# A perceiver layer with routed experts: key products ahead of gate rows, an early first expert tile, and the mixing stage's first chain inside the last attention tile

### Which function is being tuned?

```python
x = x + xattn(layernorm(x), ctx, ctx, ...)    # x: 64 x 32 x 256, ctx: 64 x 257 x 256, 16 heads
# attention part: RWKV time mixing, then channel mixing
h = rmsnorm(layernorm(x), ln1_w); sh = shift(h)
k, v = mix(h, sh, time_mix_k) @ W_key, mix(h, sh, time_mix_v) @ W_value
r = sigmoid(mix(h, sh, time_mix_r) @ W_recept)
y = layernorm(x) + (r * wkv_scan(k, v, w, u)) @ W_out
h = rmsnorm(y, ln2_w); sh = shift(h)
k2 = square(relu(mix(h, sh, time_mix_k2) @ W_key2))       # 256 -> 1024
r2 = sigmoid(mix(h, sh, time_mix_r2) @ W_recept2)
x = x + y + r2 * (k2 @ W_value2)                          # 1024 -> 256
# experts: 8, two for each token
gate = softmax(layernorm(x) @ w_gate.T); top 2
x = x + sum over the two of gate_e * (gelu(xn @ W1[e] + b1[e]) @ W2[e] + b2[e])
```

### What does the change do?

1. In the last attention tile TensorE makes chunk 0's output rows (`wo(0)`) in unit 7; after the last probabilities VectorE adds them and takes the statistics (`front(0)`), GpSimd takes the root (`first_rs(0)`), ScalarE the normalized rows (`front_rows(0)`), and TensorE transposes them (`first_rows(0)`) ahead of the last two head selections. Chunk 1's output rows (`wo(1)`) stand between chunk 0's key, value and gate products. Two PSUM bank choices depend on the chunk.
2. In each mixing step the first three key products stand ahead of the channel mixing's gate rows and wait for the first two of four low halves alone; the gate rows move to banks 2 and 3. GpSimd takes all eight low halves of the squared keys ahead of the next chunk's root. In the step after the last chunk, the place counting of chunk 2 follows the end of channel mixing. Step 0 has the same order as the others.
3. The zeroed pads behind each expert's rows are gone: ScalarE writes `routed` once with copies of `ident`, one sixteenth in each attention tile. The first expert tile's load waits for as many chunks as it needs, a number that VectorE works out, and the second tile's transposes stand in the middle of the first tile's products. GpSimd splits the last expert's second weights after `back_ready`.

```diff
 # attention, last tile and tail
+        wo_banks = lambda c: {0: 4, 1: 6}.get(c, 0)
+        row_banks = lambda c: 4 if c < 2 else 0
...
 # GpSimd
             split_o(8 * NT - 2, BT - 1, 0)
+            first_rs_of(pool, own)(0)
             split_o(8 * NT - 1, BT - 1, 1)
...
 # ScalarE, in each unit n of a tile t
+                    if n == 5:
+                        s.dma_start(routed[bass.ds(t * FILL, FILL)].rearrange("(p n) d -> p (n d)", p=P).rearrange("p (n d) -> p n d", d=P),
+                                    ident.unsqueeze(1).to_broadcast([P, FILL * D // (P * P), P])).then_inc(region_filled, 16)
...
             pt_high(8 * NT - 1)
+            front_rows_of(act)(0)
             tile_out(NT)
...
 # VectorE
             pt_low(8 * NT - 1)
+            dve.wait_ge(xbo_ready, 8)
+            row_norms(dve, own)[1](0)
             mask_out(8 * NT - 1, 1)
...
 # TensorE
+                    if last and n == 7:
...
+                        wo(0)
...
             outputs(U - 1, BT - 1, 1, U)
+            first_rows(0)
             select_heads(U - 2, BT - 1, 0)
             select_heads(U - 1, BT - 1, 1)
...
 # mixing: TensorE
-            wo(0)
-            first_rows(0)
             for i in range(6):
+                if i == 4:
+                    pe.wait_ge(ao_evac, NT)
+                    wo(1)
                 kvr(0, i)
...
-                if nx:
+                if nx and s:
                     pe.wait_ge(kvr_out, 6 * (s + 1))
                     wo(s + 1)
...
-                if cm:
-                    pe.wait_ge(mix2_lo, c * 4 + 4)
-                    need(pe, val_in, 2 * c)
-                    rows_out(5, lambda i: [(lambda part, k=k: mix216[:, 1, k, part, P * i:P * (i + 1)], w(k, WR2, D)) for k in range(KC)], r2_ps)
-
                 def key(f):
-                    if 1 <= f < 3:
-                        pe.wait_ge(r2_out, c * 2 + 3 - f)
...
                 if cm:
+                    pe.wait_ge(mix2_lo, c * 4 + 2)
+                    need(pe, val_in, 2 * c)
                     for f in range(3):
                         key(f)
+                    pe.wait_ge(mix2_lo, c * 4 + 4)
+                    need(pe, x3_out, s - 1)
+                    rows_out(2, lambda i: [(lambda part, k=k: mix216[:, 1, k, part, P * i:P * (i + 1)], w(k, WR2, D)) for k in range(KC)], r2_ps)
...
-                    value_rows([0])
+                    value_rows([0, 1])
                 if nx:
                     first_rows(s + 1)
-                if s == 0:
-                    kvr(1, 0)
-                    kvr(1, 1)
                 if cm and s < NC:
-                    value_rows([1, 2])
+                    value_rows([2])
...
-                        if f == FC - 1:
-                            takers(r)
...
+                    takers(r)
                 if nx:
-                    for i in (range(2) if s else range(2, 4)):
+                    for i in range(2):
                         kvr(s + 1, i)
...
-                    for i in range(2 if s else 4, 6):
+                    for i in range(2, 6):
                         kvr(s + 1, i)
...
 # mixing: VectorE
-                    if s == 0:
-                        front_low(1)
                     wkv_ratio(s, 1)
-                if nx and s:
+                if nx:
                     front_low(s + 1)
...
                 if s >= NC:
                     gates(r)
+                if s > NC:
                     places(r)
...
+                if s == NC:
+                    places(r)
...
 # mixing: GpSimd
+                    if cm:
+                        k2_lo_of(range(3, FC))
                     if nx:
-                        if cm:
-                            k2_lo_of(range(3, 6))
                         first_rs(s + 1)
-                        if cm:
-                            k2_lo_of(range(6, FC))
...
+                    for a in range(NC - 1):
+                        pool.wait_ge(routed_sent[a], 2 * CT * 16)
+                        pool.sem_inc(chunks_in, 1)
                     scatter(NC - 1, 0)
                     scatter(NC - 1, 1)
+                    pool.wait_ge(back_ready, 1)
                     split_w2(NE - 1)
+                    pool.wait_ge(routed_sent[NC - 1], 2 * CT * 16)
+                    pool.sem_inc(chunks_in, 1)
...
 # experts: the DMA queue's program
-            sp.wait_ge(zeros_ready, 1)
-            sp.wait_ge(pad_ready, 1)
-            for e in range(NE):
-                at_row = sp.value_load(pad_at[0:1, e:e + 1], min_val=e * REG, max_val=e * REG + TOK)
-                sp.dma_start(routed[bass.ds(at_row, RT)].rearrange("(u p) d -> p u d", p=P), zeros.unsqueeze(1).to_broadcast([P, 2, D])).then_inc(pad_sent, 16)
-            for c in range(NC):
-                sp.wait_ge(routed_sent[c], 2 * CT * 16)
-            sp.wait_ge(pad_sent, NE * 16)
             sp.wait_ge(table_ready, 1)
...
+            chunks = sp.value_load(need_first[0:1, 0:1], min_val=1, max_val=NC)
+            wait_apart(sp, chunks_in, chunks)
             load(0, 0, 0)
+            load_b2(0, 0)
+            for c in range(NC):
+                sp.wait_ge(routed_sent[c], 2 * CT * 16)
             load(1, 0, 1)
-            load_b2(0, 0)
...
 # experts: VectorE, after the table
+            own.link(v.tensor_scalar(first_e, rc[:, R_BASE:R_BASE + NE], expert_f[:, 0:1], None, ALU.is_equal))
+            own.mark(v.tensor_copy(table[:, 1], first_f))
+            own.link(v.tensor_tensor(reach, reach, first_e.unsqueeze(1).to_broadcast([P, NC - 1, NE]), ALU.mult))
+            own.link(v.tensor_reduce(reach_e, reach, AX.X, ALU.add))
+            own.link(v.tensor_scalar(reach_e, reach_e, first_f[:, 0:1], float(RT), ALU.subtract, ALU.is_lt))
+            own.link(v.tensor_reduce(missing, reach_e, AX.X, ALU.add))
+            v.tensor_scalar(need_first, missing, 1.0, 1.0, ALU.mult, ALU.add).then_inc(table_ready, 1)
...
 # experts: TensorE
                 for f in range(FC):
+                    if first and f == FC // 2:
+                        transposes(1, 0, 1)
```

More of the change, by code:

```diff
@@ L235, in perceiver_layer @@
         ew = place("ew", at["shift3"], [2, KC])
-        st1 = place("st1", at["ew"], [CT, 6])
+        st2 = place("st2", at["ew"], [CT, 6])
+        mv2 = place("mv2", at["st2"], [CT, 2])
+        ve2 = place("ve2", at["mv2"], [CT])
+        rs2 = place("rs2", at["ve2"], [CT])
+        xl = place("xl", at["rs2"], [CT, D])
+        x3T = place("x3T", at["xl"], [KC, CN])
+        cmp1 = place("cmp1", at["x3T"], [CT, NE, NE])
+        cmp2 = place("cmp2", at["cmp1"], [CT, NE, NE])
+        ek = place("ek", at["cmp2"], [KC, CN])
+        eu = place("eu", at["ek"], [KC, CN])
+        vS = place("vS", at["eu"], [KC, CN])
+        hT16 = place("hT16", at["vS"], [KC, 2, CB, SQ + 1], F16)
+        hN = place("hN", at["hT16"], [CT, D])
+        st1 = place("st1", at["hN"], [CT, 6])
         mv1 = place("mv1", at["st1"], [CT, 2])
@@ L295, in tiles_of, with first_rs_of, first_rs @@
             return x_all[:, c * CT + i:c * CT + i + n]
+        def first_rs_of(pool, own):
+            g = nc.gpsimd
+            def first_rs(a):
+                pool.wait_ge(tm_var, a + 1)
+                own.link(g.tensor_tensor(rs1[:, a % 2], ve1[:, 0:2], neghalf[:, 0:2 * CT].rearrange("p (a b) -> p a b", a=2), ALU.pow))
+                g.tensor_tensor(shift1[:, a % 2], ve1[:, 2].unsqueeze(1).to_broadcast([P, 2, CT]), rs1[:, a % 2], ALU.mult).then_inc(tm_norm, 1)
+            return first_rs
         def rwkv_pool(pool, own):
             g = nc.gpsimd
+            first_rs = first_rs_of(pool, own)
             def minus(out, a, b):
@@ L307, in difference @@
                 return ins
[L309 to L312, removed]
             def load_w1(e):
@@ L453, in front_rows, with rwkv_scalar @@
                 ins.then_inc(hn_done, 1)
+            return front_rows
+        def rwkv_scalar(act):
+            a = nc.scalar
+            front_rows = front_rows_of(act)
+            a.activation(ew[:, 0], vec[:, TD], ACT.Exp).then_inc(c_ew, 1)
+            act.wait_ge(c_ew, 2)
+            a.activation(ew[:, 1], ew[:, 0], ACT.Exp).then_inc(c_ew, 1)
             def first_norm(c):
@@ L535, in step @@
                 if cm:
[L536 to L539, removed]
                     relu(0)
@@ L545, in step @@
                         square_hi(f - 1)
-                        if f == 3 and tm:
+                        if f == 3:
+                            for p in range(2):
+                                act.wait_ge(r2_ps, c * 2 + p + 1)
+                                a.activation(r2N[:, 2 * p:2 * p + 2], PS[:, 2 + p].rearrange("p (a n) -> p a n", a=2), ACT.Tanh,
+                                             scale=0.5 / WS).then_inc(r2_out, 1)
+                        if f == 4 and tm:
                             rw_high(0)
-                        if f == 4 and rt:
+                        if f == 5 and rt:
                             scores_out()
```

(92 more changed lines are left out.)

56 lines of the change are left out of this document (15 added, 41 removed).

### What did one profiled run look like?

One profiled execution on the slowest core, in us unless ns is written; L12 is line 12 of the kernel. 1 busy time (PEld: TensorE's weight loads), 2 busy tenths in 40 slices (PEclk: granted clock), 3 DMA queues, 4 the chain that ended last, 5 costly groups with the idle time before them and its releaser, 6 DMA issues.

```text
span 1146.3 us, 27522 instructions
## 1 busy us (share of the span) xinstructions
PE 953.2 (83%) x9069; PEld 719.6 (63%) x9070; DVE 706.8 (62%) x1428; ACT 555.1 (48%) x1186; POOL 738.1 (64%) x1033
## 2 busy tenths in 40 slices
PE   4655899999999999996758898884619999999994
PEld 3344677777777777774334555463417888888883
DVE  5423577777777777776468686955455656533343
ACT  0332466666666666662315564544406454544541
POOL 8489766666666666673317565577779999900495
PEclk9887799999999999997778898887959999999997
DMA  8000011111111111170000000210244454412325
GB/s 297 0 19 11 29 46 37 37 37 46 37 37 38 45 37 37 37 220 1 1 1 1 1 1 1 74 37 8 77 158 160 157 156 141 142 46 61 99 76 168
DMA packets 61466, 74.80 MB, mean 65 GB/s; under 512 B 4464, under 2 KB 54768, under 8 KB 61168
## 3 DMA queue, kind: packets, MB, share of 16 engines
q1 hardware_dynamic: 54000, 49.08, 14.1%
q0 software_dynamic: 7424, 25.17, 6.8%
HBM read 53.79 MB, written 20.45 MB: 65 GB/s over the span
## 4 chain that ended last, share of the span: by engine, by line
PE 61%; POOL 15%; DVE 10%; issue 6%; ACT 4%; DMA 1%; SPq 1%; POOLq 0%; DVEq 0%; ACTq 0%
PE PS L1277 8%; PE PS L1261 8%; PE PS L786 8%; PE PS L1759 6%; PE PS L1730 6%; PE PS L1747 6%; PE PS L1720 5%; PE PS L1774 4%; POOL arena L301 3%; POOL arena L1071 3%; PE PS L885 2%; PE PS L803 1%; PE PS L1778 1%; DVE arena L1647 1%; DVE arena L745 1%
## 5 line engine op out<-in xcount | busy, mean ns | idle before, releaser
L1532 ACT ACTIVATE arena<-PS 128x640 f16<-128x640 f32 x128 | 90.0, 703 | 185.2 <-PE PS L1778 185.2
L786 PE MATMUL PS<-arena 128*128 128x512 f16 (+1 forms) x768 | 151.8, 360 | 13.1 <-ACT arena L480 5.7
L1223 DVE TENSOR_TENSOR arena<-arena 128x1024 f16<-128x1024 f32 x46 | 97.1, 2122 | 104.5 <-ACT arena L1119 104.5
L1628 DVE SCALAR_TENSOR_TENSOR arena<-PS,arena 128x640 f16<-128x640 f32 x128 | 105.4, 823 | 75.4 <-ACT arena L1532 75.4
L1261 PE MATMUL PS<-arena 128*128 x1104 | 124.6, 273 | 10.9 <-issue 10.9
L786 PEld LDWEIGHTS PS<-arena 128*128 128x128 f16 x768 | 79.0, 104 | 79.9 <-ACT arena L480 7.2
L1277 PE MATMUL PS<-arena 128*128 128x256 f16 x1104 | 125.4, 274 | 0.7 <-DVE arena L1206 0.7
L301 POOL TENSOR_TENSOR arena<-arena 128x512 f16<-128x512 f32 (+1 forms) x64 | 85.7, 1356 | 61.9 <-ACT arena L501 28.9
L1261 PEld LDWEIGHTS PS<-arena 128*128 128x128 f16 x1104 | 105.9, 98 | 29.6 <-issue 16.9
L1657 DVE TENSOR_REDUCE arena<-PS 128x2 f32<-128x514 f32 x128 | 88.6, 692 | 56.0 <-PE PS L1747 56.0
L1277 PEld LDWEIGHTS PS<-arena 128*128 x1104 | 106.4, 98 | 16.5 <-issue 2.9
(11 more groups left out here) (233 smaller groups left out, 1876.8 us busy)
## 6 DMA issues: line engine op xcount, KB each, us to landing
arena<-in_ctx_t SPq DMA_DIRECT2D x64, 257.0 KB, 2.8
arena<-in_w POOLq DMA_DIRECT2D x16, 1024.0 KB, 6.0
returned<-arena SPq DMA_DIRECT2D x1, 5888.0 KB, 24.1
arena<-routed SPq DMA_DIRECT2D x23, 256.0 KB, 2.7
returned<-arena SPq DMA_DIRECT2D x23, 256.0 KB, 2.2
arena<-in_b SPq DMA_DIRECT2D x23, 128.0 KB, 3.0
arena<-in_w_all SPq DMA_DIRECT2D x1, 2312.0 KB, 12.2
arena<-in_x SPq DMA_DIRECT2D x4, 512.0 KB, 7.8
```

Of the source, the lines that this page charges most:

```text
L786: ins = te.matmul(out, lhs(a), rhs(b), start=n == 0, stop=n == last)
L1223: v.tensor_tensor(hid16[:, par, f, LO], gel[:, f], hid16[:, par, f, HI], ALU.subtract).then_inc(g_lo, 1)
L1628: v.scalar_tensor_tensor(PT[:, LO], PS[:, 6:8].rearrange("p a n -> p (a n)")[:, 0:5 * P], P_SCALE, PT[:, HI], ALU.mult, ALU.subtract).then ...
```

### How fast was the old version?

| | |
|---|---|
| measured time, median of 3 (lowest to highest) | 1148.35 us (1146.31 to 1150.42) |
| the profiled execution's own time | 1147.86 us |
| its span in the profile | 1146.3 us |
| TensorE busy | 953.2 us (83%) |
| GpSimd busy | 738.1 us (64%) |
| VectorE busy | 706.8 us (62%) |
| ScalarE busy | 555.1 us (48%) |
| chain that ended last | TensorE 61%, GpSimd 15%, VectorE 10%, issue 6%, ScalarE 4%, DMA 1% |

### What did the forecast say?

The prediction read a separate bound for each of three stages: attention's end into mixing, the mixing steps' wait for GpSimd, the first expert load. Terms 2.5 + 2 + 4 + 5 = 13.5 us, less about 0.5, gave 1135.0 us; range 1127.0 to 1144.0.

### Faster or slower?

Run time stayed within half a per cent, down by 0.45%.

The changed kernel takes 1142.86 us (median; 1142.13 to 1143.98) beside 1148.35 us before: a ratio of 0.9955, 95% interval 0.9941 to 0.9970. That is 5.5 us faster, where 13.4 us were forecast.

What follows compares the result with a forecast made beforehand.

Steps and rivals of the forecast that it cites:

- The front: End of attention into mixing: residual evacuation starts near 534.5 us, right after the last probabilities are split; first keys 2.5 us earlier.
- the second chunk's part: Second chunk's output product moves in between gate products, its low part no longer splitting VectorE's work: 2 us more.
- The mixing steps: Keys ahead of gate rows return half of TensorE's 12.9 us wait for GpSimd: 6 us, less 2 us for other waits.
- The experts' start: First expert tile: without zeroed pads its load starts near 850 us; 5 us if three chunks cover it, 2 us if four.
- The fills: Fills that ScalarE now issues during attention: about 0.5 us lost.
- The rival: Attention: sixteen fills delay context loads and ScalarE by 1.2 us per tile, 19 us in all, 1154 us; chance of slower 0.09.

### Why was the prediction only partly right?

**The main cause.** The change wins about 15 us in two places and gives 10 us of it back. (The mixing stage runs in six overlapped steps, 0 to 5; the key products, gate rows and value products are those of channel mixing.) By the start of the mixing stage's step 1 the kernel is 9.05 us ahead (615.97 to 606.92 us), and the experts' products start another 6.22 us sooner after the last routing; but the new order of the mixing steps costs 8.40 us in steps 1 to 4, and the first expert tile 1.85 us. That leaves the 5.0 us that the spans show. The proof is the kernel with the front and the early tile kept and the order of key products, gate rows, low halves and value rows put back: 1132.33 us, ratio 0.9844 to the kernel before, against 0.9955 for the whole change. What remained of the gain hangs on the early tile: with its load waiting for all four chunks the kernel took 1149.86 us, ratio 0.9997. The forecast's own terms add up to 13.0 us, which from 1148.35 us gives 1135.35 us and not the 1135.0 us that was written; that slip is small beside the term that failed.

**The front: right in kind, too small.** Forecast were 2.5 us by the first keys and 2 us by the second chunk. It was 4.37 us by the first keys (0.36 us of it already there at 512 us) and 4.68 us more over step 0, of which up to 1.8 us is luck: in the six kernels with this front step 0 took 57.6 to 59.4 us, the least in the changed kernel, beside 62.27 us before. So the larger miss is the second chunk's part, forecast at 2 us: its output products stand in among the first chunk's gate products and its low half behind VectorE's ratio. No run separates these moves from the new order of step 0, so which of them won the time is not shown. The first keys still wait, as was said, for the setup behind the last attention rows: the decay memset starts at 545.15 us and the low halves of the mixed rows at 547.98 us.

**The mixing steps: this step failed.** The prediction took half of TensorE's 12.9 us wait for GpSimd's low halves of the squared keys as a gain of 6 us, less 2 us, because keys ahead of the gate rows would start the chain one row product earlier and the next chunk's root would leave its middle: 4 us shorter. The steps got 8.40 us longer, and the wait fell by 1.3 us only, to 11.6 us. The root did leave the middle: the last low half that TensorE waits for in step 1 released it 24.0 us into the step, and 25.7 us with the two orders put back. But the wait was not a price of time: the fastest kernel, with the gate rows first, has 15.1 us of it. Four things, by size:
- The two orders that came with the keys, the root behind all eight low halves and a value row moved ahead of the transposes, cost 4 us in steps 1 and 2. TensorE then stands idle for 2.26 us right ahead of time mixing's 24 output products, and these run at a granted clock of 0.60, 4.4 us instead of 2.8 us. With only these two put back the kernel took 1140.6 us.
- In step 4, where the last chunk is in channel mixing, the gate rows lie in banks that the value products need, and their tanh stood behind the fourth relu: 2.18 us of wait. With the tanh one relu earlier step 4 fell from 40.68 to 38.33 us.
- The scores and the softmax exponent, one relu later, put the routing gates' operations in front of the end of channel mixing on VectorE: about 1.1 us. With the tanh, the scores and the exponent early and the two orders back, step 4 took 37.27 us and the kernel 1137.4 us.
- Keys first bring nothing to set against this in steps 1 and 2. The first relu starts 2.7 us earlier into step 1, but the fourth key now waits behind the gate rows. With the root in its old place in both, the last low half that TensorE waits for releases it 25.7 us into step 1 with keys first and 25.4 us with the gate rows first, and 27.4 and 26.8 us into step 2. That the first member of a chain starts earlier was read as the whole chain moving.

With the two orders and the last step mended, steps 1 to 4 take 214.88 us, beside 210.88 us with the gate rows first and 212.89 us before, and the kernel takes 1137.4 us beside 1132.3 us. Of these 5 us about 1 us is there before step 1, where the two programs are the same (607.89 and 606.90 us), and 3.0 us lie in step 3, where the granted clock of the first 9 us is 0.85 with the gate rows first and 0.67 with keys first. The kernel before, also with gate rows first, has 0.71, so the order alone does not explain it. This stays open.

**The experts' start: the condition held, the wait was named only in part.** Forecast were 5 us, and 2 us if the first tile needed all four chunks, because the zeroed pads stood between the table and the first load. Three chunks cover the tile, and the load came 6.7 us earlier, at 849.30 us. But the pads were not the only thing in the way: without them, and with the wait for the last chunk's scatters, the load starts at 855.27 us, against 855.96 us before, 0.7 us and not 2 us. Before, the wait for the scatters ended at 854.2 us and that for the pads at 855.1 us; the chain showed only the later of them. So the gain comes from having dropped both.

**The first tile's loss was not foreseen.** It gives back 1.85 us, 8.67 us instead of 6.82 us: its first 24 products take 5.17 us at a granted clock of 0.51, and the second tile's transposes stand in its middle. Before, two tiles' transposes came ahead of it, its 48 products took 6.39 us, and the clock was 0.84 over them. No run took the transposes out of the middle again, so how much of the loss they make is not shown.

**The fills cost nothing, where half a microsecond was allowed for.** The sixteen writes of `routed` that ScalarE issues stand in the attention tiles. From 120 to 512 us the attention loop takes 392.22 us after (120.17 to 512.39) and 392.27 us before (120.48 to 512.75). The rival that would have made the kernel 19 us slower did not happen.

On the clock the Trainium skill, "TensorE: Matmul & The Clock Gate", section "What's actually happening", says that the throttled state is the default and that activity releases it. The trace agrees: the same 24 products are granted 0.60, a mix of the levels 1.2 and 2.4 GHz, behind 2.26 us of idle time, and 1.00 where value products run right up to them.

### What carries over to other kernels?

A wait of 13 us on a chain of three engines is not a reserve of 13 us: starting the first link earlier helps only as far as the next links have their inputs, so follow the last link and not the first. The fastest kernel here has 15 us of this wait. When a reorder moves an operation between two others on an in-order engine, list what each of its neighbours releases (here a tanh that frees banks, an exponent that opens the gates, a root that opens the next chunk), because here the side moves cost about 7 us, and the main move brought no gain that a run shows. And when two waits end within a microsecond of each other, removing the one that the chain names buys no more than that microsecond: take away the other too.

### What did the runs show of the hardware?

A pause of 2.26 us in front of a block of 24 products cost 1.6 us more in the block itself, through the granted clock. The clock had just come back: in the changed kernel's step 1 it was 0.64 from 630.90 to 636.00 us, behind small groups of products with waits between them, 0.99 from there to 641.57 us, and 0.60 in the block. With the two orders put back it fell once, 0.52 from 627.00 to 632.35 us and 0.71 from there to 641.09 us, and the block ran at 1.00.

The sixteen fills that ScalarE issues, 1152 KB each, land in 6.1 us each at the median, and the loop around them did not get longer (392.22 us, 392.27 us before).

One operation of 256 elements on VectorE took 1.98 us at 816.16 us, where its neighbours of the same shape took 0.42 us; GpSimd ran a scatter issue until 816.65 us and an operation on two tiles from 816.67 to 817.83 us. In the kernel with the softmax exponent one relu earlier the same operation took 0.43 us, and four operations of 8 elements each, which now met such a pair on GpSimd, took 2.49 us together instead of 0.75 us. The Trainium skill, "Advanced Engine Details and Errata", section "Mode Summary", says that VectorE's second SBUF port is shared with GpSimd, so that GpSimd instructions and two-port instructions of VectorE block each other. Whether the long operations here fall under that rule no run shows: both engines' work moved at once.
